# One-hot marks padded to 128 rows, and the fourth layer of a graph network rebuilt on them, its maximum in sets of four banks

## The chip, the cores and the metric

The kernel runs on one core of a Trainium2 chip. The metric is the device time of one execution in microseconds (us). The engines are TensorE (PE; its weight loads PEld), VectorE (DVE), ScalarE (ACT), GpSimd (POOL) and SyncE (SP), which here only issues DMAs.

## The reference

Four layers over a graph of 3125 nodes and 103125 edges (`src`, `dst`), with 64 features per node. Each layer computes `x = x + f(relu(layernorm(x)))`. The layers are a three-step mean aggregation (SAGE), an attention layer with one head (GATv2), ten steps of a normalised sum (APPNP), and an attention layer with four heads, which the change rebuilds:

```
xw = (x @ W).reshape(n, 4, 64)
alpha = a_src[src2] + a_dst[dst2] + a_edge        # each (edges, 4)
alpha = where(alpha >= 0, alpha, 0.2 * alpha)
amax = segment_max(alpha, dst2)
ae = exp(alpha - amax[dst2])
attn = ae / segment_sum(ae, dst2)[dst2]
agg = segment_sum(xw[src2] * attn, dst2)
```

Here `src2` and `dst2` are the edges and one loop per node; `a_edge` comes from 16 attributes of each edge, and a loop's attributes are the mean over the edges that enter its node. The layer ends in a projection, an ELU, a residual and a layer norm.

## The kernel before

Nodes lie in 25 chunks of 125 (`LO` = 125 partitions, `CH` = 25 chunks). The edges are first sorted on the chip, by source and destination chunk, into 1504 tiles of 128 slots, so that all edges of a tile have one source chunk and one destination chunk; empty slots are marked. Four tiles with one destination chunk are a group: 376 groups (`NG`), 94 halves of 4 groups (`NH`), 47 double halves (`IT`). Each edge pass is a hardware loop over groups, of 4 (`KG`) or 8 (`KT`) groups an iteration. The order of the work is written out by hand; engines wait for each other by semaphores, and stages stand behind barriers. At each half `chunks_of` (L561) loads the chunk numbers into registers, on PE and on DVE, one load of 4 or 16 numbers.

A gather is a matmul with a one-hot matrix (125 x 128) as weights and the chunk's node values as moving operand; the values are split in three bf16 parts that add up to fp32, and DVE adds the parts when it reads PSUM. A sum over edges is a matmul with the one-hot the other way round (128 x 125). There are two ways to make a one-hot.

*Marks* (`Marks`, L658ff). For each edge three rows per side stand in DRAM (the number within the chunk and its square in two parts). SP loads them for a half into rows 0 to 5 of an SBUF tile of 8 rows that was filled with ones. A matmul of these with `g.axis` (8 rows) gives 1 - (a - b)^2, and ScalarE's Relu of it is the one-hot. `Hots.spread` (L1130) makes two 512-column matmuls per group (source and destination side), `Hots.compare` (L1137) the two Relus. The build of edge counts (L739), layer two's maximum (L1377) and layer two's sum (L1477) use marks too. With the axis scaled by -FAR, the same matmul masks foreign edges for a maximum.

*Rows* (`Rows`, L1597ff), in layer four. A matmul spreads a row of slot numbers over the partitions (94 rows of weights, L1611), ScalarE copies it out of PSUM (L1621), and DVE compares it with the partition number (L1625). The one-hot the other way round is made on DVE (L1625ff) for the attributes and on ScalarE (`ColumnHots`, L580 and L585) in the sum.

The stages that the change touches, in order: `build_counts`. Layer two: `gat2_score` (gathers L1214 and L1217 of 198 columns, eight a group; DVE adds the parts, L1260; ScalarE, GpSimd and DVE bend and weigh, L1235, L1189, L1267; SP writes the gathered values to DRAM, the stash), `turn_stacked` (L1292, transposes the scores into rows, part and rest stacked in one of 128), `raise_maxima` (L1338, one bank of PSUM of eight per group: a marks matmul and a score-row matmul of 512 columns each, one reduction over 512, L1405, and a maximum into the destination's cell, L1395), `gat2_sum` (L1414). Layer four (`layer_gat`, L2133): `score_pass` (gathers of 12 columns, L1684; sums the edge attributes with fp32 one-hots, L1665), `empty_scores` (L2362), `turn_scores` (L1062), `max_pass` (L1758: for each group and head a mask matmul L1785 and two row matmuls L1788 into one of four banks, and a reduction over 512, L1830), `sum_pass` (L1839: per tile three gathers of h L1880 and one of the maxima L1876 into one bank, subtraction L1984, exponential L1934, four scalings L1957 of 256 elements, an fp32 matmul of 260 columns L1893 in two passes, an addition L1969). `run_up` is a row of 18 matmuls without use for the result, ahead of a loop.

## Time and profile before

| | |
|---|---|
| median of 3 runs | 9385.84 us (9382.46 to 9389.43) |
| the profiled execution's own time | 9387.89 us |
| its span | 9386.1 us |
| PE busy | 7540.5 us (80%) |
| PEld busy | 5202.2 us (55%) |
| DVE busy | 5511.0 us (59%) |
| ACT busy | 3411.6 us (36%) |
| POOL busy | 1445.1 us (15%) |

The span is the execution from its first to its last instruction. Busy times of engines overlap, so that they don't add up to it. The granted clock is a share of TensorE's full speed: 0.50 is its level of 1.2 GHz and 1.00 that of 2.4 GHz. In the timeline a line is one instruction or several alike, with the time at which the first begins and how long they take together; "[1.10 <-PE ...]" is the engine's idle time before it and what ended it. Since an instruction's end overlaps the next one's start, the distance of starts is the pace.

### The profile page before, as it was taken

How to read it: one execution, taken by the hardware profiler on the slowest of the kernel's cores; microseconds unless marked ns; L12 is line 12 of the kernel's file. 1: busy time of each engine (PE TensorE's matmuls, PEld its weight loads, DVE VectorE, ACT ScalarE, POOL GpSimd, SP SyncE). 2: the span in 40 equal slices, each digit the busy share in tenths (PEclk: the TensorE clock that was granted, in tenths of full speed). 3: DMA queues.
4: the chain of work that ended last, by engine and by line, in shares of the span. 5: the costliest groups of instructions: out<-in, count | busy, mean ns of one | idle time of the engine just before them, and what ended most of it. 6: DMA issues, size and time to landing. Idle time of an engine off the chain costs nothing. (4 is left out here: it accounts for less than half of the span.)

```text
span 9386.1 us, 187631 instructions
## 1 busy us (share of the span) xinstructions
PE 7540.5 (80%) x46504; PEld 5202.2 (55%) x46505; DVE 5511.0 (59%) x17878; ACT 3411.6 (36%) x7766; POOL 1445.1 (15%) x1976
## 2 busy tenths in 40 slices
PE   1554542777668999999995997999899999999996
PEld 0433331444544444324774995888766665666664
DVE  6555554555325555563114445666699998777775
ACT  2100000444404555203770002343322224788884
POOL 0777774000002222100000000000000000000000
PEclk9999999555665555557997995555599999999997
DMA  1000001000201111001333000000000000000000
GB/s 62 3 3 3 3 3 36 3 3 3 84 2 46 53 54 53 24 5 48 92 89 84 2 2 21 0 0 0 0 0 0 0 0 0 0 0 0 0 0 4
DMA packets 147280, 183.71 MB, mean 20 GB/s; under 512 B 40165, under 2 KB 140893, under 8 KB 145403
## 3 DMA queue, kind: packets, MB, share of 16 engines
q1 hardware_dynamic: 119638, 173.93, 6.2%
q0 software_dynamic: 27520, 8.06, 1.3%
q8 instruction: 90, 1.47, 0.1%
q14 instruction: 32, 0.25, 0.0%
HBM read 100.36 MB, written 80.60 MB: 19 GB/s over the span
## 5 line engine op out<-in xcount | busy, mean ns | idle before, releaser
L501 POOL DMA_INDIRECT slots<-place_stage,place_stage_i x825 | 983.8, 1192 | 359.9 <-issue 357.3
L1830 DVE TENSOR_REDUCE gat_max_group_top<-gat_max_ps_m 125x1 f32<-125x512 f32 x1504 | 960.9, 688 | 1.6 <-PE gat_max_ps_m L1788 1.6
L1788 PE MATMUL gat_max_ps_m<-gat_rows_rows,g_ident_b 94*125 94x512 bf16 x3008 | 897.1, 379 | 0.0
L1893 PE MATMUL gat_sum_ps_y<-gat_sum_y,gat_sum_oh 128*125 128x260 f32 x3016 | 786.5, 405 | 76.9 <-DVE gat_sum_y L1957 64.0
L1665 PEld LDWEIGHTS gat_score_ps_a<-gat_attr_attr,gat_score_oh 128*125 128x125 f32 x3016 | 723.8, 331 | 138.0 <-issue 103.0
L1957 DVE TENSOR_TENSOR gat_sum_y<-gat_sum_ps_x,gat_sum_y 128x256 f32<-128x256 f32 x1504 | 566.2, 418 | 210.1 <-ACT gat_sum_y L1934 209.6
L1260 DVE TENSOR_REDUCE gat_score_z<-gat_score_ps_x 128x264 f32<-128x792 f32 x376 | 369.6, 983 | 489.7 <-PE gat_score_ps_x L1217 489.7
L1893 PEld LDWEIGHTS gat_sum_ps_y<-gat_sum_y,gat_sum_oh 128*125 128x125 f32 x3016 | 550.1, 192 | 192.6 <-DVE gat_sum_y L1957 106.3
L1621 ACT ACTIVATE gat_score_wide<-gat_score_ps_row 125x512 bf16<-125x512 f32 x758 | 411.3, 594 | 630.9 <-PE gat_score_ps_row L1611 630.3
L1665 PE MATMUL gat_score_ps_a<-gat_attr_attr,gat_score_oh 128*125 x3016 | 633.0, 333 | 0.0
L779 DVE TENSOR_TENSOR first_counts<-first_counts,build_blk 125x125 f32 x1504 | 430.8, 286 | 340.3 <-PE build_blk L747 136.4
L1137 ACT ACTIVATE gat_score_hot<-gat_score_ps_apart 125x512 bf16<-125x512 f32 x752 | 408.1, 594 | 514.8 <-PE gat_score_ps_apart L1130 514.7
L1019 PE MATMUL prop_acc<-prop_parts,second_counts 125*125 125x192 bf16 x6250 | 531.1, 249 | 69.1 <-DMA second_counts<-countsd 46.6
L392 PE MATMUL place_ps_t<-g_ident_b,place_oh_d 125*25 125x125 bf16 x832 | 124.0, 304 | 565.8 <-DVE place_oh_d L426 565.8
L1785 PE MATMUL gat_max_ps_m<-gat_max_hot,g_off_diag 125*125 125x512 bf16 x1504 | 571.8, 380 | 0.0
L1019 PEld LDWEIGHTS prop_acc<-prop_parts,second_counts 125*125 125x125 f16 x6250 | 529.0, 139 | 71.2 <-issue 46.8
L723 ACT ACTIVATE build_oh<-build_ps_a 128x1000 bf16<-128x1000 f32 x376 | 377.2, 1004 | 489.7 <-PE build_ps_a L739 489.7
L1214 PE MATMUL gat_score_ps_x<-gat_l_parts,gat_score_hot 125*128 x1504 | 499.2, 363 | 62.3 <-ACT gat_score_hot L1137 62.3
L1788 PEld LDWEIGHTS gat_max_ps_m<-gat_rows_rows,g_ident_b 94*125 x3008 | 411.0, 137 | 233.6 <-issue 1.4
L1621 ACT ACTIVATE gat_max_wide<-gat_max_ps_row 125x512 bf16<-125x512 f32 x379 | 226.4, 597 | 842.2 <-PE gat_max_ps_row L1611 842.2
L415 ACT ACTIVATE place_oh_t<-place_ps_t 25x500 f32<-25x500 bf16 x208 | 120.0, 577 | 1105.0 <-PE place_ps_t L392 1105.0
L1217 PE MATMUL gat_score_ps_x<-gat_r_parts,gat_score_hot 125*128 x1504 | 508.8, 370 | 0.0
(430 smaller groups left out, 14500.1 us busy)
## 6 DMA issues: line engine op xcount, KB each, us to landing
stash<-gat_score_z SPq DMA_DIRECT2D x376, 132.0 KB, 1.7
gat_sum_z<-stash SPq DMA_DIRECT2D x376, 132.0 KB, 2.1
countsd<-first_counts SPq DMA_DIRECT2D x1, 17089.8 KB
second_counts<-countsd SPq DMA_DIRECT2D x1, 17089.8 KB
slots<-place_stage,place_stage_i POOLq DMA_INDIRECT x825, 2.6
load_recs<-slots SPq DMA_DIRECT2D x2, 4512.0 KB, 14.8
sort_attrs<-in_edge_attr_dram SPq DMA_DIRECT2D x1, 6445.3 KB
slots<-decode_empty POOLq DMA_DIRECT2D x1, 4512.0 KB, 71.7
```

The costliest lines, as they stand in the source:

```text
L501: pool.indirect_dma_start(out=rows, out_offset=bass.IndirectOffsetOnAxis(stage_i[:, half, t:t + 1], 0), in_=stage[:, half, t, :], in_offse ...
L779: v.tensor_tensor(cells, cells, blk[k % 4][:, t * LO:(t + 1) * LO], ALU.add).then_inc(added, 1)
L1019: mm = pe.matmul(acc[cd % B][:, 0:3 * D], counts[:, (cs * CH + cd) * LO:(cs * CH + cd + 1) * LO], parts[k][:, cs, :], start=(cs == 0), sto ...
L1214: pe.matmul(out, hots.hot[0][k % HOT][:, e], l_parts[:, bass.ds(cs, 1), :].rearrange("p a f -> p (a f)"), start=True, stop=False)
L1217: mm = pe.matmul(out, hots.hot[1][k % HOT][:, e], r_parts[:, bass.ds(cd, 1), :].rearrange("p a f -> p (a f)"), start=False, stop=True)
L1621: act.activation(self.wide[s][b][:, :], self.ps[s][0:LO, :], ACT.Copy).then_inc(self.copied, 1)
L1665: mm = pe.matmul(ps_a[b][:, 0:A], oh[b][:, t, 0:LO], attr[:, bass.ds(col + t, 1), :].rearrange("p a h -> p (a h)"), start=(t == 0), stop=( ...
L1785: pe.matmul(bank[:, :], g.off_diag[0:LO, 0:LO], dst_rows.hot[0][k][:, :], start=True, stop=False)
L1788: mm = pe.matmul(bank[:, :].rearrange("p (u e) -> p u e", u=GRP), one, rows[:, k * GRP:(k + 1) * GRP, h, part, :], start=False, stop=(part ...
L1830: v.tensor_reduce(group_top[b][:, h:h + 1], ps_m[(k * H + h) % 4][:, :], AX_X, ALU.max).then_inc(reduced, 1)
L1893: mm = pe.matmul(ps_y[b][:, 0:M], oh[b][:, t, 0:LO], y[b][:, t, :], start=(t == 0), stop=(t == GRP - 1))
L1957: return v.tensor_tensor(y[b][:, t:t + w, 0:H * D].rearrange("p t (h f) -> p t h f", h=H), ps_x[b][:, t * D:(t + w) * D].rearrange("p (t a ...
```

## The change

`Marks.rows` and `g.axis` grow from 8 to 128 rows. GpSimd clears the axis before its 8 rows are loaded, so that rows 8 to 127 of it are zero; the marks have ones there; SP's loads are still 6 rows. In `turn_stacked` the clearing of the padding gets a semaphore of its own, and it now serves layer four too, with four heads.

Layer four is built like layer two. `gat_score` replaces `score_pass`: the one-hots come from marks (`Hots`, and four matmuls of 125 columns a group for the other way round, with one Relu of 500); a source gather has 204 columns, three parts of h (64) and of a_src (4); a destination gather of 12 columns adds a_dst onto the same places; the attribute sums are bf16 matmuls of 12 columns, of attributes that are split beforehand. DVE adds the parts (4 x 68 x 3 elements), adds the edge's attributes to the four scores, and adds the attribute sums to their cell. SP writes z (h and a_src + a_dst of each edge) to the DRAM tensor `stash_h`. The bend by 0.2 is done once at the end for all scores. GpSimd only fills marks. Each PE iteration of 8 groups makes for group n first the loads (where n is a multiple of 4), then the gathers of n, then the columns and spreads of n + 2.

`raise_four` replaces `max_pass`: eight matmuls of 512 columns fill a set of four banks (two sets fill PSUM); ScalarE copies the upper 256 of each bank to SBUF; DVE takes the maximum of the lower 256 with the copy into `pair`, and reduces `pair` over 256; there is no `run_up`.

`gat_sum` replaces `sum_pass`: z comes back from DRAM, eight groups ahead; PE makes a destination spread of 512 columns, four column matmuls of 125, four of 12 columns for the maxima, and the fp32 sums as before. ScalarE makes two Relus (512 and 500) and the exponential. DVE adds the parts of the maxima, subtracts, scales four times and adds. `load3`, `turn3`, `Rows`, `ColumnHots`, `score_pass`, `max_pass`, `sum_pass`, `turn_scores` and `empty_scores` go; before the scores of layer four, all records (`recs`) are loaded and their attributes split in three.

The diff, cut to its core; of the removed functions, whose text stands above, only the calls are shown, and the indentation is halved:

```diff
+      @block.gpsimd
+      def _(pool):
+        pool.memset(g.axis[:, :, :, :], 0.0).then_inc(axis_clear, 1)
...
-        sp.dma_start(g.axis[:, :, :, :], g.axis_dram).then_inc(out, 16)
+        sp.wait_ge(axis_clear, 1)
+        sp.dma_start(g.axis[0:KM, :, :, :], g.axis_dram).then_inc(out, 16)
...
-    self.rows = [st.sb(f"marks{h}", [KM, SPAN], BF16) for h in range(2)]
+    self.rows = [st.sb(f"marks{h}", [P, SPAN], BF16) for h in range(2)]
...
       def _(pool):
-        pool.memset(part[:, :, :, :, IT:P // 2], 0.0).then_inc(split, 1)
+        pool.memset(part[:, :, :, :, IT:P // 2], 0.0).then_inc(emptied, 1)
...
+        pe.wait_ge(emptied, 1)
-          pe.wait_ge(split, h + 2)
+          pe.wait_ge(split, h + 1)
...
+def raise_four(nc, g, name, rows, top):
+  H, SIDE = HEADS, GRP * P // 2
...
+    aside = [st.sb(f"aside{k}", [LO, H, SIDE], F32) for k in range(2)]
+    pair = [st.sb(f"pair{k}", [LO, H, SIDE], F32) for k in range(2)]
+    ps_m = [st.ps(f"ps_m{k}", [LO, H, 512], F32) for k in range(2)]
...
+        pe.sem_inc(paired, 2)
+        with pe.Fori(0, IT) as i:
+          one = g.pick[:, bass.ds(i, 1)].to_broadcast([P, LO])
+          for k in range(KT):
+            if k % GH == 0:
+              pe.wait_ge(marks.loaded[k // GH], i * 16 + 16)
+            pe.wait_ge(paired, i * KT + k + 1)
+            for h in range(H):
+              pe.matmul(ps_m[k % 2][:, h, :], g.axis[:, 1, 1, :], marks.group(k // GH, k % GH),
+                   start=True, stop=False)
+              mm = pe.matmul(ps_m[k % 2][:, h, :], one, rows[:, h, k * GRP * P:(k + 1) * GRP * P],
+                     start=False, stop=True)
+            mm.then_inc(masked, 1)
+      @block.scalar
+      def _(act):
+        with act.Fori(0, IT) as i:
+          for k in range(KT):
+            n = i * KT + k
+            act.wait_ge(masked, n + 1)
+            act.wait_ge(paired, n + 1)
+            act.activation(aside[k % 2][:, :, :], ps_m[k % 2][:, :, SIDE:], ACT.Copy).then_inc(copied, 1)
...
+        with v.Fori(0, IT) as i:
+          for k in range(KT):
+            n, b = i * KT + k, k % 2
+            if k % GH == 0:
+              chunk = chunks_of(nc, v, where[:, GH - 1:], i * 2 + k // GH, GH)
+            v.wait_ge(copied, n + 1)
+            v.wait_ge(reduced, n + 1)
+            v.tensor_tensor(pair[b][:, :, :], ps_m[b][:, :, 0:SIDE], aside[b][:, :, :], ALU.max
+                    ).then_inc(paired, 1)
+            raise_top(n, chunk[k % GH], 1 - b)
+            v.wait_ge(paired, n + 3)
+            v.wait_ge(raised, n + 2)
+            v.tensor_reduce(group_top[b][:, :], pair[b][:, :, :], AX_X, ALU.max).then_inc(reduced, 1)
...
+def gat_score(nc, g, l_parts, d_parts, recs, attr_parts, attr_sum, scores):
...
+  W = 3 * D3
+  ROOM = 256
...
+    oh = [st.sb(f"oh{k}", [P, GRP, LO], BF16) for k in range(4)]
+    z = [st.sb(f"z{k}", [P, GRP, D3], F32) for k in range(KT)]
...
+    SUMS = 2 * ROOM - 2 * A3
...
+          pe.wait_ge(hot_col, m + 1)
           for t in range(GRP):
...
+            mm = pe.matmul(ps_o[k % 2][:, t * LO:(t + 1) * LO], marks.tile(h, q, t), g.axis[:, 0, 1, :],
+                   start=True, stop=True)
+          mm.then_inc(apart_col, 1)
+        def ahead(half, m, k):
+          columns(half, m, k)
+          hots.spread(pe, half, m, k)
+        def gather(i, n, k, chunk, cd):
...
+          for t in range(GRP):
+            out = ps_x[k % 2][:, t * ROOM:t * ROOM + W]
+            e = slice(t * P, (t + 1) * P)
+            pe.matmul(out, hots.hot[0][k % HOT][:, e],
+                 l_parts[:, bass.ds(chunk[(k % GH) * GRP + t], 1), :].rearrange("p a f -> p (a f)"),
+                 start=True, stop=False)
+            pe.matmul(out.rearrange("p (s f) -> p s f", s=3)[:, :, D:D3], hots.hot[1][k % HOT][:, e],
+                 d_parts[:, bass.ds(cd, 1), :].rearrange("p a (s h) -> p (a s) h", s=3),
+                 start=False, stop=True)
+          pe.wait_ge(hot_col, n + 3)
+          for t in range(GRP):
+            mm = pe.matmul(ps_x[k % 2][0:LO, SUMS:SUMS + A3], oh[k % 4][:, t, :],
+                   attr_parts[:, bass.ds(n * GRP + t, 1), :].rearrange("p a f -> p (a f)"),
                    start=(t == 0), stop=(t == GRP - 1))
...
+          mm.then_inc(gathered, 1)
...
+            act.wait_ge(apart_col, n + 1)
+            act.wait_ge(gathered, n + 1)
+            act.activation(oh[k % 4][:, :, :].rearrange("p t l -> p (t l)"), ps_o[k % 2][:, 0:GRP * LO],
+                   ACT.Relu).then_inc(hot_col, 1)
+            hots.compare(act, n, k, gathered)
...
+        def collect(i, n, k):
+          v.wait_ge(gathered, n + HOT + 1)
...
+          v.tensor_reduce(z[k][:, :, :],
+                  ps_x[k % 2][:, :].rearrange("p (t x) -> p t x", t=GRP)[:, :, 0:W]
+                  .rearrange("p t (s f) -> p t f s", s=3), AX_X, ALU.add).then_inc(used, 1)
+        def score(n, k):
...
+          v.tensor_tensor(scores[:, bass.ds(n * GRP, GRP), :], z[k][:, :, D:D3],
+                  recs[:, bass.ds(n * GRP, GRP), 2:REC], ALU.add).then_inc(scored, 1)
+        def add_attr(n, k, chunk):
...
+          v.tensor_tensor(cell, cell, ps_x[k % 2][0:LO, SUMS:SUMS + A3], ALU.add).then_inc(attr_added, 1)
...
+            add_attr(n, k, chunk[k % GH])
+            collect(i, n, k)
+            score(n, k)
...
+        v.scalar_tensor_tensor(out=scores[:, :, :], in0=scores[:, :, :], scalar=0.2, in1=scores[:, :, :],
+                   op0=ALU.mult, op1=ALU.max).then_inc(scored, 1)
...
+def gat_sum(nc, g, scores, top_parts, total):
...
+    z = [st.sb(f"z{k}", [P, GRP, D3], F32) for k in range(RING)]
...
+    def load_z(sp, n, k):
+      sp.dma_start(z[k][:, :, :].rearrange("p t f -> p (t f)"),
+             g.stash_h[bass.ds(n, 1), :, :].rearrange("a p f -> p (a f)")).then_inc(z_in[k], 16)
...
+        def ahead(half, m, k):
...
+            pe.wait_ge(hot_row, m)
+          pe.matmul(ps_r[:, :], g.axis[:, 0, 1, :], marks.group(h, q), start=True, stop=True).then_inc(spread, 1)
...
+            pe.wait_ge(hot_col, m - 1)
+          for t in range(GRP):
+            mm = pe.matmul(ps_o[k % 2][:, t * LO:(t + 1) * LO], marks.tile(h, q, t), g.axis[:, 0, 1, :],
+                   start=True, stop=True)
+          mm.then_inc(apart_col, 1)
+        def tops(m, k, cd):
+          pe.wait_ge(hot_row, m + 1)
+          pe.wait_ge(collected, m + 1)
+          for t in range(GRP):
+            mm = pe.matmul(ps_b[k % 2][:, t * A3:(t + 1) * A3], hot[k % 4][:, t * P:(t + 1) * P],
+                   top_parts[:, bass.ds(cd, 1), :].rearrange("p a f -> p (a f)"),
+                   start=True, stop=True)
...
+        def collect(n, k):
+          pe.wait_ge(hot_col, n + 1)
...
+          for t in range(GRP):
+            mm = pe.matmul(ps_y[k % 2][:, 0:M], oh[k % 4][:, t, :], y[k % 2][:, t, :],
+                   start=(t == 0), stop=(t == GRP - 1))
...
+        def step(i, to, last):
...
+              if m % GH == 0:
+                to = chunks_of(nc, pe, dsts_pe, i * 2 + m // GH, GH)
+              tops(i * KT + m, m, to[m % GH])
...
+              ahead(i * 2 + (m + 1) // GH, i * KT + m + 1, m + 1)
...
+        def hots(m, k):
+          act.wait_ge(spread, m + 1)
...
+          act.activation(hot[k % 4][:, :], ps_r[:, :], ACT.Relu).then_inc(hot_row, 1)
...
+          act.activation(oh[k % 4][:, :, :].rearrange("p t l -> p (t l)"), ps_o[k % 2][:, 0:GRP * LO], ACT.Relu
+                 ).then_inc(hot_col, 1)
+        def weigh(n, k):
+          act.wait_ge(lowered, n + 1)
+          act.wait_ge(summed, n + 1)
+          act.activation(y[k % 2][:, :, H * D:M], below[k % 2][:, :, :], ACT.Exp).then_inc(weighed, 1)
...
+            weigh(i * KT + k, k)
...
+              hots(i * KT + k + 3, k + 3)
...
+        def part_sum(m, k):
+          v.wait_ge(topped, m + 5)
...
+          v.tensor_reduce(below[k % 2][:, :, :].rearrange("p t h -> p (t h)"),
+                  ps_b[k % 2][:, 0:GRP * A3].rearrange("p (t s h) -> p t h s", t=GRP, s=3),
+                  AX_X, ALU.add).then_inc(collected, 1)
+        def lower(m, k):
+          v.wait_ge(collected, m + 3)
+          v.tensor_tensor(below[k % 2][:, :, :], scores[:, bass.ds(m * GRP, GRP), :], below[k % 2][:, :, :],
+                  ALU.subtract).then_inc(lowered, 1)
...
+        def scale(k, t, w):
+            y[k % 2][:, t:t + w, 0:H * D].rearrange("p t (h f) -> p t h f", h=H),
+            z[k][:, t:t + w, 0:D].rearrange("p t (a f) -> p t a f", a=1).to_broadcast([P, w, H, D]),
+            y[k % 2][:, t:t + w, H * D:M].rearrange("p t (h a) -> p t h a", a=1).to_broadcast([P, w, H, D]),
             ALU.mult)
...
+          v.tensor_tensor(cell, cell, ps_y[k % 2][:, 0:M], ALU.add).then_inc(added, 1)
...
+              part_sum(n + 1, k + 1)
+            v.wait_ge(weighed, n + 1)
+            v.wait_ge(z_in[k], i * 16 + 16)
+            v.wait_ge(summed, n + 1)
+            scale(k, 0, 1)
+            scale(k, 1, 1)
...
+              lower(n + 1, k + 1)
+            scale(k, 2, 1)
+            scale(k, 3, 1).then_inc(scaled, 1)
...
+              if k == 0:
+                before = chunks_of(nc, v, dsts_pe, i * KT - 1, 1, 1)
+                add(n - 1, k + 1, before[0])
+              else:
+                add(n - 1, k + 1, chunk[(k - 1) % GH])
...
+              chunk = chunks_of(nc, v, dsts_pe, i * 2 + k // GH, GH)
...
+            done(v.tensor_copy(hx[:, :, D:D3], a_sd[:, :, 0:H]))
+            split3(v, done, hx[:, :, :], l_parts[:, :, :].rearrange("p c (s f) -> p c s f", s=3),
+               rest[:, :, :])
+            split3(v, done, a_sd[:, :, H:2 * H], d_parts[:, :, :].rearrange("p c (s h) -> p c s h", s=3),
+               rest4[:, :, :])
...
+            split3(v, done, recs[:, :, 2:REC], attr_parts[:, :, :].rearrange("p n (s h) -> p n s h", s=3),
+               rest_a[:, :, :])
+      gat_score(nc, g, l_parts, d_parts, recs, attr_parts, attr_sum, scores)
...
-      rows = s2.sb("rows", [NI, U, H, 2, P], BF16)
-      turn_scores(nc, g, "gat_turn", H, scores, rows)
-      max_pass(nc, g, "gat_max", H, rows, top)
+      rows = s2.sb("rows", [P, H, 2 * HALF * P], BF16)
+      turn_stacked(nc, g, "gat_turn", H, scores, rows)
+      raise_four(nc, g, "gat_max", rows, top)
...
-    sum_pass(nc, g, "gat_sum", H, scores, top_parts, h_parts, slots, total)
+    gat_sum(nc, g, scores, top_parts, total)
...
-    g.axis = st.sb("axis", [KM, 2, 2, LO], BF16)
+    g.axis = st.sb("axis", [P, 2, 2, LO], BF16)
...
+    g.stash_h = nc.dram_tensor("stash_h", (NG, P, GRP * D3), F32, kind="Internal").ap()
```

## Rows read from the trace of the kernel before

**Rows 1.** Busy us of each engine, granted clock, DMA share, GB/s, in eight stages.

```profile
1590.00:2397.00 807.00, 614.89 (x3022) 346.28 (x3023) 463.60 (x1491) 377.19 (x376) 24.43 (x2) 0.51 0.01 3
2850.00:3843.00 993.00, 927.91 (x3755) 490.80 (x3752) 519.09 (x1126) 519.49 (x1122) 271.67 (x376) 0.50 0.16 54
3868.00:4327.00 459.00, 459.00 (x752) 133.20 (x751) 284.02 (x749) 0.00 (x0) 0.00 (x0) 0.50 0.02 5
4351.00:4931.00 580.00, 579.52 (x4877) 432.89 (x4874) 105.68 (x376) 422.63 (x1492) 0.00 (x0) 1.00 0.34 90
...
5738.00:6760.00 1022.00, 1019.45 (x6772) 866.90 (x6768) 705.14 (x3761) 408.03 (x752) 70.36 (x375) 0.50 0.00 0
6760.00:6814.00 54.00, 25.49 (x129) 22.46 (x129) 23.75 (x16) 18.98 (x32) 0.00 (x0) 0.50 0.00 0
6814.00:7883.00 1069.00, 1065.32 (x4891) 649.26 (x4890) 1035.51 (x2259) 226.38 (x379) 0.00 (x0) 1.00 0.00 0
7898.00:9276.00 1378.00, 1253.47 (x9785) 918.78 (x9784) 979.67 (x3385) 1099.26 (x3010) 69.88 (x375) 0.97 0.00 0
```

**Rows 2.** The timeline in layer two's score stage: start, us, engine, instruction, idle before.

```profile
3000.06 0.35 PE L1214 MATMUL gat_score_ps_x<-gat_l_parts,gat_score_hot 125*128 x1
...
3001.19 0.37 PE L1217 MATMUL gat_score_ps_x<-gat_r_parts,gat_score_hot 125*128 x1
...
3001.49 1.11 PE L1130 MATMUL gat_score_ps_apart<-gat_score_marks,g_axis 8*125 8x512 bf16 x2
...
3002.21 1.08 ACT L1137 ACTIVATE gat_score_hot<-gat_score_ps_apart 125x512 bf16<-125x512 f32 x2 [1.08 <-PE gat_score_ps_apart L1130]
...
3002.53 0.35 PE L1214 MATMUL gat_score_ps_x<-gat_l_parts,gat_score_hot 125*128 x1
...
3003.18 0.42 ACT L1235 ACTIVATE gat_score_bent<-gat_score_z 128x256 f32<-128x256 f32 x1
...
3005.65 0.10 PEld L1214 LDWEIGHTS gat_score_ps_x<-gat_l_parts,gat_score_hot 125*128 125x128 bf16 x1 [1.40 <-issue]
```

**Rows 3.** The timeline of DVE in layer two's maximum.

```profile
4103.26 0.69 DVE L1405 TENSOR_REDUCE gat_max_group_top<-gat_max_ps_m 125x1 f32<-125x512 f32 x1 [1.10 <-PE gat_max_ps_m L1379]
...
4104.05 0.69 DVE L1405 TENSOR_REDUCE gat_max_group_top<-gat_max_ps_m 125x1 f32<-125x512 f32 x1
```

**Rows 4.** The timeline of DVE in the build stage.

```profile
2000.11 3.29 DVE L779 TENSOR_TENSOR first_counts<-first_counts,build_blk 125x125 f32 x8
```

**Rows 5.** The timeline of TensorE in layer four's score stage.

```profile
6752.34 0.36 PE L1684 MATMUL gat_score_ps_x<-gat_a_parts,gat_score_hot 125*128 x8
```

**Rows 6.** The timeline of layer two's turn, ScalarE.

```profile
3851.10 1.08 ACT L1334 ACTIVATE gat_rows<-gat_turn_turned 128x512 bf16<-128x512 bf16 x2 [9.40 <-PE gat_turn_turned L1324]
...
3852.40 1.09 ACT L1334 ACTIVATE gat_rows<-gat_turn_turned 128x512 bf16<-128x512 bf16 x2 [0.21 <-PE gat_turn_turned L1324]
```

**Rows 7.** DVE's timeline in layer four's maximum; then groups (busy us, mean ns).

```profile
7877.29 1.88 DVE L1830 TENSOR_REDUCE gat_max_group_top<-gat_max_ps_m 125x1 f32<-125x512 f32 x3
...
L463 DVE TENSOR_TENSOR place_prod<-sort_attrs,sort_wh 125x512 f32<-125x512 f32 x104 | 72.0, 692 | 14.9
...
L723 ACT ACTIVATE build_oh<-build_ps_a 128x1000 bf16<-128x1000 f32 x376 | 377.2, 1004 | 489.7 <-PE build_ps_a L739 489.7
```

**Rows 8.** The timeline of layer four's sum: TensorE, its weight loads, DVE.

```profile
8504.71 2.02 PE L1893 MATMUL gat_sum_ps_y<-gat_sum_y,gat_sum_oh 128*125 128x260 f32 x8
8506.56 0.38 PE L1611 MATMUL gat_sum_ps_row<-gat_row_src,g_ident_b 94*128 94x512 bf16 x1
...
8504.71 1.61 PEld L1893 LDWEIGHTS gat_sum_ps_y<-gat_sum_y,gat_sum_oh 128*125 128x125 f32 x8 [0.20 <-DVE gat_sum_y L1957]
...
8504.67 0.21 DVE L1979 TENSOR_REDUCE gat_sum_below<-gat_sum_ps_x 128x16 f32<-128x48 f32 x1
...
8506.46 1.09 DVE L1957 TENSOR_TENSOR gat_sum_y<-gat_sum_ps_x,gat_sum_y 128x256 f32<-128x256 f32 x3 [0.91 <-ACT gat_sum_y L1934]
```

680 lines of the change are left out of this document (241 added, 439 removed).

## The prediction

> **What bounds the kernel now.** I read the stretches of each stage first [rows 1], because the engine shares of the page average over stages with different limits. The rows of that view are, in order: the count of edges per block pair ("build"), layer two's scores, maximum and sum, and layer four's scores, turn, maximum and sum. TensorE is busy nearly all of five of them (927.91 of 993 us, 459.00 of 459, 579.52 of 580, 1019.45 of 1022, 1065.32 of 1069), and two columns tell why it is slow in some: the granted clock is 0.50 (1.2 GHz) in both score stages and in layer two's maximum, and 1.00 or 0.97 (2.4 GHz) in both sums and in layer four's maximum. So a busy engine isn't sufficient for the higher level. What the stages at 0.50 have beside this is much time in matmuls of few rows: a pair of marks matmuls of 8 rows takes 1.11 us of a group of 2.47 [rows 2] (the gathers beside them have 125 rows), and in layer two's maximum every second matmul is one. Layer four's maximum, at 1.00, has 94 and 125 rows throughout. I take it that 8 rows give the clock nearly nothing to see and that 128 will. Layer four's scores (0.50) have fp32 matmuls of four columns, which the change drops.
>
> Then the rhythm inside each stage, from the timeline. Layer two's score group starts at 3000.06 and the next at 3002.53, 2.47 us later; every fourth also loads registers, and the next start is 3.12 later, with 1.40 us of waiting for issue [rows 2]. Its eighth gather starts at 3001.19, seven steps of 0.16 after the first, and the marks at 3001.49, 0.30 later: 0.14 lost. From the marks to the next gather it is 1.04, where 2 x 512 columns at 1.2 GHz are 0.853: 0.19 lost. Both losses stand where the rows go from 125 to 8 and back.
>
> **The change, part by part.** The marks and their axis grow from 8 to 128 rows (the added axis rows are zero), layer four is built again after layer two's pattern, and its maximum works on sets of four banks. Each term is the stage after less its stretch of [rows 1].
>
> A. *Layer two's scores, 993.* If the clock stays low, only the two losses go: 2.47 - 0.33 = 2.14, say 2.17 us, 376 groups, plus 94 x 0.65 for the loads: 880 (-113). If it rises, TensorE's 2.17 halves to about 1.1 and ScalarE is next: 1.08 + 0.42 less overlap, 1.45 [rows 2]; DVE's 519.09 us over 376 groups are 1.38 [rows 1]. Four groups and an exposed load of 1.45 (the 1.40 of the row) are 7.25 us, x 94 = 681 (-312). A load gap leaves TensorE idle for over a microsecond and may pull the clock down each time. I take a mix, 765, **-228** (ends -113 and -312).
>
> B. *Layer two's maximum, 459.* DVE's reductions follow each other by 0.79 and one in four waits 1.10 [rows 3]: 4 x 0.79 + 1.10 = 4.26 per four groups, x 94 = 400. TensorE needs 4 x 0.853 = 3.41 for them even at 1.2 GHz once the losses at the switches are gone, so it is no longer the limit: **-59** (ends 0 and -75).
>
> C. *Layer two's sum, 580*, runs at 1.00 and keeps a matmul of 3 rows between full ones, so the number of switches stays: **0** (+-15).
>
> D. *Build, 807.* Its additions run 8 in 3.29 us [rows 4], about 0.43 apart; sixteen and a gap of 1.5 are 8.4 us per four groups, x 94 = 790, so DVE sets the time, and faster marks hide behind it: **-5** (0 to -15).
>
> E. *Before layer four's scores* the slot transposes go and a load of all records and three splits of 6016 elements come; the edge attributes were loaded before as well. **0** (+-15).
>
> F. *Layer four's scores, 1022.* A group now has 2 marks matmuls of 512 columns, 4 of 125, 4 gathers of 204, and 8 of 12 columns. At 1.2 GHz: 1024 + 500 + 816 + 96 = 2436 columns, 2.03 us, and some 0.45 for the small ones, which are addressed by register and wait for comparisons, so I price them above the eight in 0.36 us of [rows 5]: 2.5. Four and a load remainder of 0.55 are 10.5, x 94 = 990. At 2.4 GHz ScalarE is the limit, 1.08 for the two comparisons [rows 2] and half of that for the third: 1.62, taken 1.75; loads stand in front of the gather with one group less of cover than in layer two, so 1.40 plus a refill of 0.7: 9.1 x 94 = 855. I take the middle, a little to the low clock because of that gap: 945, **-77** (ends -32 and -167). The stash of z by SP, 139 KB a group, is the size that layer two already writes in a group of 2.47 us.
>
> G. *Turn and ends, 54.* 32 copies at 0.65 (pairs start 1.30 apart [rows 6]) are 20.8, and 6.5 to fill; the one late bend of 6016 elements 6.5, own scores 3; a pass over empty slots goes. 39: **-15**.
>
> H. *Layer four's maximum, 1069.* Now DVE's four reductions of 512 stand 0.60 apart (three in 1.88), four and a comparison and a raise per group. The change has a pair maximum of 1024 elements with one operand in PSUM. The nearest row is the 512-element tensor-tensor at 692 ns: less a fixed 0.15, it is 1.06 per thousand, so 1.24 for 1024. One reduction of 1024: the same slope as [rows 7], 1.23. The raise is hidden for the most part: 2.43 with overlaps. ScalarE copies 1024 at the 1004 ns of 1000 elements [rows 7], beside it. TensorE has 8 matmuls of 512 columns, 1.71 us at 2.4 GHz. A set's own round is 1.71 + 1.05 + 1.24 and some 0.15 of signals, 4.15, over two sets 2.08, below DVE's 2.43. Four and 0.3 for loads are 10.0, x 94 = 940, and 8 at the start: **-120**. Ends: at 2.1 a group, 880 (-190); if the clock falls, TensorE needs 8 x 0.427 = 3.41 x 376 = 1283 (+214). There is no run of matmuls ahead of the loop any more, so that the stage must rise out of the turn's 0.50 by itself; I think it does, since at 1.2 GHz TensorE would be without a pause.
>
> I. *Layer four's sum, 1378*, goes from 3.67 a group. Kept are the eight fp32 matmuls with 260 columns, 1.85 from 8504.71 to 8506.56 [rows 8]. The twelve gathers of h go (z is read back), and there are 4 of 12 columns (0.11 from [rows 5] at the doubled clock, with a margin), one marks matmul of 512 (0.21) and four of 125 (0.21): 2.4 us. DVE has four scalings of 0.33 (three in 1.09), the addition 0.34, the sum of parts 0.21 and one more of 0.17: 2.04. ScalarE loses squares and two wide copies and has 512 + 500 elements and an exponential, 1.3. TensorE's 2.4 with 0.15 for loads and waits, 2.55 x 376 + 15 = 975: **-403**. Ends: DVE's pace plus waits, 2.3 a group (-503), and 2.95, where the new chain from parts over exponential to scaling is exposed once a group (-250).
>
> The sum: -228 - 59 - 5 - 77 - 15 - 120 - 403 = -907 on the profiled execution's own 9387.89 us (span 9386.1), which is 2 us over the median of the runs, 9385.84. So **8480 us**.
>
> The Trainium skill, "TensorE: Matmul & The Clock Gate", in "Part 1: The HAM clock gate", tells of a throttle that is released by how busy TensorE has recently been, and says nothing of rows. The trace doesn't agree: 0.50 at 927.91 busy of 993, 1.00 at 1065.32 of 1069 [rows 1]. By that rule padding would leave each clock as it is; this is rival 2. The same page, "Part 3: Packing small matmuls", says that a weight load overlaps running matmuls only if it goes to other rows of the array. By that, 128-row marks would put their weight loads in the open. The trace again doesn't bear it out: the eight weight loads of 128 rows, 1.61 us in all, begin with the eight matmuls, 2.02 us, and lie beside them [rows 8]; by the rule A alone would be dearer by two weight loads of some 0.10 a group, 75 us, and the total 8555. The sum stands without that cost.
>
> **The rivals.**
> 1. Both score stages keep 2.4 GHz throughout: A gives 681 and F 855, together 174 less: 8306. For it: TensorE is loaded 60% even with the gaps. Against: the gap of some 1.4 us in every four groups. Chance 0.15.
> 2. The clock follows busy time or something else that padding doesn't change. Scores stay low (880 and 990, +160 against my terms), the rest as forecast: 8640. For it: no row shows an 8-row stage with other rows. Chance 0.08.
> 3. Zero rows count for nothing to the clock. Scores low as in 2, and layer four's maximum falls to 1.2 GHz because half of its matmuls are marks: 1283 against 949, +334: 8640 + 334 = 8974. Layer four's sum keeps its clock by the fp32 matmuls, as now. Chance 0.08.
> 4. The slower side: as 3, and the sum falls too. Its eight fp32 matmuls take twice 1.85, the rest twice 0.53 and the losses at switches: about 4.43 a group and 1665 in all, +690 on my 975: 9664. It decides when the sum's group passes 3.69 us, since 8974 + 376 x (3.69 - 2.55) = 9403, 0.2% above before. For it: in the low stages eight rows or padded rows have their share of the time. Against: 1.85 of 2.55 us is full-height fp32, at 0.97 now. Chance 0.04.
> 5. The change isn't faster where it says: the pair maximum adds a step (a copy, a maximum over halves, then a reduction) to a DVE that was already the limit with 1035.51 of 1069; at 3.41 a group this is H's upper end and lands at 8814. Chance 0.05.
>
> **How the numbers follow.** The forecast holds 0.60, with an own range of 8330 to 8700 (A and F together -95 to +150, I -60 to +110, H -50 to +60, not all at once). 1 to 5 hold 0.40 in all. The range 8250 to 8760 takes in 1 and 2 and leaves out 3, 4 and 5. All but 4 are faster by over 0.2% (about what a measurement of this kernel can tell from no change); within 0.2% only an accident of 4 lands: 0.95, 0.01, 0.04.
>
> **What would show it.** A and F: granted clock over 0.6 in both score stages, group starts 1.5 to 2.2 apart, and the losses of 0.14 and 0.19 gone. B: about 400 us with DVE the busy one. H: 2.5 a group, DVE over 90%, clock 1.00. I: about 2.55 a group, TensorE over 90%. Wrong are the reasons if both score stages show 0.50 (2 or 3), if layer four's maximum shows 0.50 (3), or if its group is over 2.7 at full clock (the pair maximum is dearer than its elements).

## The result, and the profile after

The changed kernel takes 8441.84 us (median of 4 runs, 8439.07 to 8443.78); the kernel before took 9384.78 us in runs beside it. The ratio is 0.8994, with a 95% interval of 0.8979 to 0.901. The forecast was 8480 with 8250 to 8760. The span fell from 9386.1 to 8439.0 us, by 947.

The lengths below run from the first to the last TensorE or DVE instruction of a stage's function, those of the sequencers included, so that they hold its start and end and are some us longer than the stretches of [rows 1]. Where a clock is given with such a length, it is the mean over that length.

| step | stage | before | after | change | forecast |
|---|---|---|---|---|---|
| A | layer two's scores | 1009.0 | 751.1 | -258 | -228 |
| B | layer two's maximum | 472.4 | 395.2 | -77 | -59 |
| C | layer two's sum | 598.9 | 585.1 | -14 | 0 |
| D | build | 820.3 | 820.1 | 0 | -5 |
| E | up to layer four's scores | 98.1 | 94.1 | -4 | 0 |
| F | layer four's scores | 1034.4 | 978.3 | -56 | -77 |
| G | from there to its maximum | 53.5 | 35.6 | -18 | -15 |
| H | layer four's maximum | 1069.4 | 938.0 | -131 | -120 |
| I | layer four's sum | 1383.8 | 999.4 | -384 | -403 |

F contains the late bend of 6.5 us that the forecast had counted in G. What is missing to 947 lies in a few us between stages.

The stretches of the changed kernel that answer to [rows 1] (busy us of PE, PEld, DVE, ACT, POOL; granted clock, DMA share, GB/s):

```profile
1590.00:2397.00 807.00, 573.63 (x3026) 354.65 (x3026) 462.64 (x1491) 376.94 (x376) 24.11 (x2) 0.51 0.01 3
2846.00:3578.00 732.00, 535.80 (x3751) 367.49 (x3750) 497.63 (x1115) 498.56 (x1120) 270.00 (x373) 0.93 0.21 72
3607.00:3982.00 375.00, 256.95 (x751) 80.74 (x749) 278.56 (x736) 0.00 (x0) 0.00 (x0) 0.91 0.02 6
4012.00:4575.00 563.00, 563.00 (x4850) 416.92 (x4848) 104.79 (x373) 420.00 (x1488) 0.00 (x0) 1.00 0.34 92
5382.00:6334.00 952.00, 793.63 (x6730) 604.98 (x6729) 492.83 (x1119) 583.55 (x1119) 0.00 (x0) 0.76 0.16 57
6340.00:6387.00 47.00, 17.22 (x128) 11.11 (x128) 30.03 (x19) 17.39 (x32) 7.49 (x3) 0.50 0.01 4
6392.00:7315.00 923.00, 727.16 (x2999) 378.02 (x2997) 901.09 (x1123) 382.89 (x375) 0.00 (x0) 1.00 0.01 2
7342.00:8318.00 976.00, 920.13 (x6314) 722.19 (x6315) 738.15 (x2598) 436.88 (x1113) 0.00 (x0) 1.00 0.20 55
```

The clock comes first: layer two's scores and maximum went from 0.50 to 0.93 and 0.91, layer four's scores from 0.50 to 0.76, and its maximum stayed at 1.00. In layer two's scores TensorE is busy for 535.80 of 732 us where it was for 927.91 of 993: no longer the limit there. DVE limits layer four's maximum (901.09 of 923), as forecast.

Layer two's scores in the timeline of the changed kernel, TensorE with one weight load (PEld), and then ScalarE; these answer to [rows 2]:

```profile
3200.66 0.25 PE L1153 MATMUL gat_score_ps_x<-gat_l_parts,gat_score_hot 125*128 x1
...
3201.34 0.87 PE L1069 MATMUL gat_score_ps_apart<-gat_score_marks,g_axis 128*125 128x512 bf16 x2
3202.07 0.26 PE L1153 MATMUL gat_score_ps_x<-gat_l_parts,gat_score_hot 125*128 x1
...
3203.38 0.26 PE L1153 MATMUL gat_score_ps_x<-gat_l_parts,gat_score_hot 125*128 x1
...
3204.15 0.68 PE L1069 MATMUL gat_score_ps_apart<-gat_score_marks,g_axis 128*125 128x512 bf16 x2
3207.13 0.26 PE L1153 MATMUL gat_score_ps_x<-gat_l_parts,gat_score_hot 125*128 x1 [2.30 <-issue]
3207.13 0.10 PEld L1153 LDWEIGHTS gat_score_ps_x<-gat_l_parts,gat_score_hot 125*128 125x128 bf16 x1 [2.59 <-issue]
...
3200.64 1.09 ACT L1076 ACTIVATE gat_score_hot<-gat_score_ps_apart 125x512 bf16<-125x512 f32 x2 [1.90 <-PE gat_score_ps_apart L1069]
...
3201.92 1.09 ACT L1076 ACTIVATE gat_score_hot<-gat_score_ps_apart 125x512 bf16<-125x512 f32 x2
```

Groups start 1.41 and 1.31 us apart here, and the ScalarE rows 1.28, where it was 2.47; over the whole stage the groups without register loads take 1.43 us in the mean, and those with them 3.54. In front of these, the matmuls stand idle for 2.30 us (0.58 in the same place before) and the weight loads for 2.59 (1.40 before [rows 2]).

Layer four's maximum, groups and timeline of DVE; they answer to [rows 7]:

```profile
L1438 DVE TENSOR_REDUCE gat_max_group_top<-gat_max_pair 125x4 f32<-125x1024 f32 x376 | 458.8, 1220 | 0.0
L1433 DVE TENSOR_TENSOR gat_max_pair<-gat_max_ps_m,gat_max_aside 125x1024 f32<-125x1024 f32 x376 | 457.4, 1217 | 31.6 <-DVE gat_max_group_top L1438 21.2 <-ACT gat_max_aside L1409 10.4
...
6900.27 1.22 DVE L1433 TENSOR_TENSOR gat_max_pair<-gat_max_ps_m,gat_max_aside 125x1024 f32<-125x1024 f32 x1
6901.40 0.15 DVE L1424 TENSOR_TENSOR gat_top<-gat_top,gat_max_group_top 125x4 f32 x1
6901.52 1.22 DVE L1438 TENSOR_REDUCE gat_max_group_top<-gat_max_pair 125x4 f32<-125x1024 f32 x1
6902.66 1.21 DVE L1433 TENSOR_TENSOR gat_max_pair<-gat_max_ps_m,gat_max_aside 125x1024 f32<-125x1024 f32 x1
```

The pair maximum costs 1217 ns (forecast 1.24 us) and the reduction 1220 (1.23); a group is 2.39 us.

### The profile page after: what moved, and what is told of

It reads as the page before. It is cut to its first block and busy times, and to the rows that moved or that the text cites. A ratio compares the mean times of both kernels' runs of the same rounds, so it can differ in the third digit from the quotient of the medians.

```text
span 8439.0 us, 163109 instructions
## 1 busy us (share of the span) xinstructions
PE 5996.8 (71%) x41177; PEld 4288.8 (51%) x41178; DVE 4936.9 (59%) x13348; ACT 3060.1 (36%) x6239; POOL 1320.3 (16%) x1232
## 5 line engine op out<-in xcount | busy, mean ns | idle before, releaser
L1076 ACT ACTIVATE gat_score_hot<-gat_score_ps_apart 125x512 bf16<-125x512 f32 x1504 | 814.9, 598 | 277.8 <-PE gat_score_ps_apart L1069 277.3
L1396 PE MATMUL gat_max_ps_m<-gat_max_marks,g_axis 128*125 128x512 bf16 x1504 | 590.5, 393 | 202.9 <-DVE gat_max_pair L1433 195.8
L1951 DVE TENSOR_TENSOR gat_sum_y<-gat_sum_z,gat_sum_y 128x256 f32<-128x256 f32 x1504 | 568.7, 419 | 231.6 <-ACT gat_sum_y L1917 231.6
L1069 PE MATMUL gat_score_ps_apart<-gat_score_marks,g_axis 128*125 128x512 bf16 x1504 | 583.4, 463 | 43.7 <-DMA gat_score_marks<-marks 38.0
L1409 ACT ACTIVATE gat_max_aside<-gat_max_ps_m 125x1024 f32<-125x1024 f32 x376 | 384.7, 1023 | 550.5 <-PE gat_max_ps_m L1398 550.5
L1398 PE MATMUL gat_max_ps_m<-gat_rows_rows,g_pick 128*125 128x512 bf16 x1504 | 571.7, 380 | 0.0
L1557 ACT ACTIVATE gat_sum_hot<-gat_sum_ps_t,gat_scores 128x125 f32<-128x125 f32 x1504 | 424.6, 366 | 152.6 <-PE gat_sum_ps_t L1507 152.5
L1433 DVE TENSOR_TENSOR gat_max_pair<-gat_max_ps_m,gat_max_aside 125x1024 f32<-125x1024 f32 x376 | 457.4, 1217 | 31.6 <-DVE gat_max_group_top L1438 21.2
L1438 DVE TENSOR_REDUCE gat_max_group_top<-gat_max_pair 125x4 f32<-125x1024 f32 x376 | 458.8, 1220 | 0.0
L724 PE MATMUL build_ps_a<-g_axis,build_marks 128*128 128x250 bf16 x1504 | 389.3, 413 | 61.6 <-DMA build_marks<-marks 61.6
```

The costliest lines, as they stand in the source:

```text
L1069: pe.matmul(self.ps[s][:, :], self.g.axis[:, 0, s, :], self.marks.group(h, q), start=True, stop=True).then_inc(self.apart, 1)
L1076: act.activation(self.hot[s][k % HOT][:, :], self.ps[s][:, :], ACT.Relu).then_inc(self.ready, 1)
L1396: pe.matmul(ps_m[k % 2][:, h, :], g.axis[:, 1, 1, :], marks.group(k // GH, k % GH), start=True, stop=False)
L1398: mm = pe.matmul(ps_m[k % 2][:, h, :], one, rows[:, h, k * GRP * P:(k + 1) * GRP * P], start=False, stop=True)
L1433: v.tensor_tensor(pair[b][:, :, :], ps_m[b][:, :, 0:SIDE], aside[b][:, :, :], ALU.max).then_inc(paired, 1)
L1438: v.tensor_reduce(group_top[b][:, :], pair[b][:, :, :], AX_X, ALU.max).then_inc(reduced, 1)
```

## The experiments

### Eight rows of marks again

```diff
-        return self.rows[h][:, q * GRP * P:(q + 1) * GRP * P]
+        return self.rows[h][0:8, q * GRP * P:(q + 1) * GRP * P]
...
-                            pe.matmul(ps_m[k % 2][:, h, :], g.axis[:, 1, 1, :], ...
+                            pe.matmul(ps_m[k % 2][:, h, :], g.axis[0:8, 1, 1, :], ...
```

and so for every marks matmul.

> The changed kernel, but every matmul of marks again takes 8 rows of marks and axis (the values are the same). Theory C: a matmul of 8 rows gives the clock next to nothing, and each step from full rows to 8 and back loses 0.14 to 0.19 us. Then layer two's scores go back to about 993 us at a clock of 0.50, its maximum to 459, its sum to 589. Layer four's scores, now 958, come to about 1090 at 0.50. Layer four's maximum, now 932 at 1.00, is four times layer two's pair of matmuls, 4 x 1.22 us a group, up to 1835 at 0.50. Layer four's sum gains 50. In all about 9870 us. Rival S: only the switches cost, the clock is set by something else and stays as it is in the changed kernel: about 60 us each in three score and maximum stages, 8620 to 8680 in all, clocks over 0.75.

Measured: 9829.92 us, ratio to before 1.0475 (1.0457 to 1.0492): the rebuilt kernel without the padding is slower than the kernel before. The stages: layer two's scores 1008.7, its maximum 470.9, its sum 597.6; layer four's scores 1082.7, its maximum 1854.8, its sum 1018.9. The windows of layer two's scores and layer four's maximum:

```profile
2850.00:3838.00 988.00, 924.92 (x3732) 489.02 (x3730) 515.20 (x1118) 516.86 (x1119) 270.89 (x375) 0.50 0.16 54
...
6838.00:8686.00 1848.00, 1844.97 (x3008) 534.75 (x3008) 930.42 (x1126) 384.65 (x376) 0.00 (x0) 0.50 0.00 1
```

Theory C holds in every stage but one (layer four's sum took 20 us more, not 50), rival S falls. Of the 1388 us between this run and the changed kernel 917 lie in layer four's maximum.

### Padding alone, in the kernel before

```diff
-        self.rows = [st.sb(f"marks{h}", [KM, SPAN], BF16) for h in range(2)]
+        self.rows = [st.sb(f"marks{h}", [P, SPAN], BF16) for h in range(2)]
...
-        g.axis = st.sb("axis", [KM, 2, 2, LO], BF16)
+        g.axis = st.sb("axis", [P, 2, 2, LO], BF16)
```

(As in the change, GpSimd clears the axis first.)

> The kernel before with nothing but the padding of marks and axis to 128 rows; layer four is untouched. Theory C: all that the changed kernel wins in layer two comes from this, 257 in the scores, 77 in the maximum, 14 in the sum: 9385 - 348 = 9037 us, clock of the scores 0.93. Rival S: the clocks stay at 0.50 and only the switches go: 880 and 400 in the two stages, 9385 - 172 = 9213 us.

Measured: 9038.00 us, ratio 0.963 (0.9614 to 0.9646). That is theory C's sum, and rival S's 9213 falls. Layer two's stages are 751.4, 394.8 and 584.9 us, those of the changed kernel, with clocks of 0.93 and 0.90; layer four's are as before. So 346 of the 943 us come from the padding in layer two, and 596 from the rebuilt layer four, which needs the padding itself.

### 32, 64 and 66 rows

The same edit with 32, 64 and 66 in place of 8.

> The changed kernel with marks and axis of 32 rows in all matmuls. Theory C with rows counted in proportion: 32 rows are a quarter of full height, the score stages are at or near 0.50, layer two's scores between 880 and 993 us, layer four's maximum falls to a low clock too and takes over 1283. Rival B: the clock and the switches go by blocks of rows of which 8 already fill one: every stage as with 8 rows, layer two's scores 993.

> The same with 64 rows. Theory C in proportion: clocks between those of 8 and of 128 rows; layer two's scores 740 to 900 us, layer four's maximum between 932 and 1283. Rival F: only full height (all four quarters of the rows) counts, or only it spares the switch: as with 32 rows.

> The changed kernel with 66 rows of marks and axis in all matmuls, two more than in the run with 64, where layer four's maximum stood at 1855 us and a clock of 0.50. Rival F2: the loss at each switch comes from a step in height between 64 and 65 rows, and the stalls of the switches are what keeps the clock down: without them all is as with 128 rows, 8442 us, clocks 0.93 and 1.00. Theory C in proportion: the switches go, but the clock counts half the rows; layer two's scores lie between 880 (low) and 751, layer four's maximum may fall to 1283 at 0.50; 8500 to 9000 us.

Measured: 9827.42, 9810.27 and 8615.14 us, in one run each. With 32 rows every stage is within 3 us of the run with 8, as rival B said; theory C's ranges leave room for that too. With 64 rows both theory C in proportion and rival F missed: layer four's maximum stayed at 1854.8 us and 0.50, above C's 1283, but layer two's scores took 958.4 us at a clock of 0.63, below the 1008.7 of 8 and 32 rows and above C's 900. The matmul pairs of layer four's maximum show what the heights up to 64 have in common, in the timelines of the runs with 8, 64 and 66 rows:

```profile
7000.01 0.68 PE L1396 MATMUL gat_max_ps_m<-gat_max_marks,g_axis 8*125 8x512 bf16 x1
7000.62 0.69 PE L1398 MATMUL gat_max_ps_m<-gat_rows_rows,g_pick 128*125 128x512 bf16 x1
```

```profile
7000.17 0.69 PE L1398 MATMUL gat_max_ps_m<-gat_rows_rows,g_pick 128*125 128x512 bf16 x1
7000.79 0.68 PE L1396 MATMUL gat_max_ps_m<-gat_max_marks,g_axis 64*125 64x512 bf16 x1
```

```profile
6999.65 0.38 PE L1398 MATMUL gat_max_ps_m<-gat_rows_rows,g_pick 128*125 128x512 bf16 x1
6999.87 0.38 PE L1396 MATMUL gat_max_ps_m<-gat_max_marks,g_axis 66*125 66x512 bf16 x1
```

With 8, 32 and 64 rows beside 128 every matmul of 512 columns starts 0.61 us after the last, against 0.427 for 512 columns at 1.2 GHz: 0.19 us lost each time, whatever the small height. With 66 rows it is 0.22 us at 2.4 GHz with nothing lost, and in layer two's maximum of that run, at 1.2 GHz, 0.43:

```profile
3900.18 0.63 PE L1320 MATMUL gat_max_ps_m<-gat_rows,g_pick 128*125 128x512 bf16 x1
3900.61 0.63 PE L1318 MATMUL gat_max_ps_m<-gat_max_marks,g_axis 66*125 66x512 bf16 x1
```

So there is a step between 64 and 66 rows, as rival F2 says. Layer two's sum shows a second one. Each of its groups has a matmul of 3 rows, four of marks, and full ones of 128 rows. The runs with 8 and with 64 rows:

```profile
4501.11 0.38 PE L1503 MATMUL gat_sum_ps_t<-gat_top_rows,gat_sum_ones 3*128 x1
4501.34 0.38 PE L1507 MATMUL gat_sum_ps_t<-g_axis,gat_sum_marks 8*128 8x125 bf16 x4
```

```profile
4501.49 0.38 PE L1503 MATMUL gat_sum_ps_t<-gat_top_rows,gat_sum_ones 3*128 x1
4501.81 0.40 PE L1507 MATMUL gat_sum_ps_t<-g_axis,gat_sum_marks 64*128 64x125 bf16 x4
```

From the 3 rows to the marks it is 0.22 us (median) with marks of 8 or 32 rows and 0.31 with 64, 66 or 128; from the marks to the full matmuls it is 0.14 or 0.15 with 8, 32 or 64 rows and 0.06 with 66 or 128, and to the second full matmul another 0.16 where it is 0.11. So at 2.4 GHz the step from 3 rows costs 0.09 us and the one from the marks 0.14 (in two parts), and 64 rows pay both. The former in 376 groups is most of the 39 us by which this stage is longer with 64 rows (636.8 us) than with 8 (597.6). The Trainium skill, "TensorEngine Tiling (Array Packing)", "Key Properties", says that a change of tiling mode drains the engine, and the modes that the page lists have 32, 64 or 128 rows. The trace agrees: 3 rows stand beside 8 or 32 without a loss, 64 rows lose beside 3 and beside 128, and 66 beside 128 do not.

The second half of F2 holds in one stage and falls in three, by the windows of the runs with 64 rows (layer two's scores) and with 66 rows (layer two's scores and maximum, layer four's scores and maximum):

```profile
2850.00:3790.00 940.00, 815.33 (x3746) 448.88 (x3744) 515.51 (x1119) 517.40 (x1121) 270.38 (x375) 0.63 0.16 56
```

```profile
2850.00:3690.00 840.00, 644.47 (x3736) 459.72 (x3735) 509.64 (x1118) 505.96 (x1120) 271.26 (x375) 0.77 0.18 63
3718.00:4099.00 381.00, 334.43 (x752) 131.54 (x750) 282.83 (x747) 0.00 (x0) 0.00 (x0) 0.53 0.02 6
5495.00:6515.00 1020.00, 951.17 (x6745) 709.83 (x6742) 498.12 (x1129) 585.09 (x1122) 0.00 (x0) 0.50 0.15 54
6562.00:7491.00 929.00, 737.63 (x3008) 380.99 (x3008) 903.26 (x1126) 385.10 (x376) 0.00 (x0) 1.00 0.01 2
```

Two rows more take layer four's maximum from 0.50 to 1.00 and from 1854.8 to 937.8 us, its length with 128 rows: there the steps held the clock down, and not the height. Whether they do it by the time that they lose or otherwise, no run separates. In the other three stages the instructions and their order are those of 128 rows, there is no loss between marks and full matmuls, and yet the clocks are lower (0.77, 0.53 and 0.50 against 0.93, 0.91 and 0.76) and the two score stages longer, 859.4 and 1039.7 us against 751.1 and 978.3. The height of the marks is thus a second effect besides the steps. Layer two's scores show it with steps too: 32 and 64 rows take them alike, and the clock is 0.50 and 0.63. The run with 66 rows is a single one, but the clock isn't chance: in the eight kernels with 128 rows layer two's maximum has 0.87 to 0.91 over its length, and this one 0.53. Layer two's maximum takes 396.3 us at 0.53 and 395.2 at 0.91: there only the steps mattered for the time.

### Zeros in the padded marks

```diff
-            eng.memset(self.rows[h][:, :], 1.0).then_inc(self.ones_set, 1)
+            eng.memset(self.rows[h][:, :], 0.0).then_inc(self.ones_set, 1)
+            eng.wait_ge(self.ones_set, 2 * h + 1)
+            eng.memset(self.rows[h][0:KM, :], 1.0).then_inc(self.ones_set, 1)
```

and SP waits for four fills in place of two.

> The changed kernel with rows 8 to 127 of the marks filled with zeros instead of ones (the axis rows are zero there anyway, so that the values are the same; GpSimd fills each tile twice). Theory C: the clock counts rows that are used, whatever stands in them: 8442 to 8450 us, the same clocks. Rival Z: it follows the data that moves through the array: the score stages and layer four's maximum fall to 0.50, 8800 us or more.

Measured: 8468.68 us in one run. Layer two's and four's scores are 753.1 and 982.3 us at 0.93 and 0.75, layer four's maximum 941.4 at 0.99, and the changed kernel has the same three clocks over these lengths. So theory C holds in the clocks: ones and zeros in rows whose axis is zero are the same to it, and rival Z falls. The total is 19 us above the expected range: the two further fills by GpSimd take 1.79 us each ahead of each of seven stages, 25 of the 27 us.

### Eight banks, one reduction each, in layer four's maximum

```diff
-            raise_four(nc, g, "gat_max", rows, top)
+            raise_maxima(nc, g, "gat_max", H, rows, top)
```

> The changed kernel, with layer four's maximum done by layer two's function for four heads: eight banks used one after the other, one reduction over 512 by head straight from PSUM, no copy and no pair. Theory D: the pair maximum (1024 elements) and the reduction after it (1024) read as many elements as four reductions over 512, so the trick saves only fixed costs; four reductions 0.60 apart and the raise are 2.5 to 2.6 us a group against 2.47 with pairs: stage 950 to 980 instead of 938, in all 8455 to 8485 us. Rival H: the sets of four banks are where the gain against the kernel before (1069) came from: 2.75 a group or more, 1040 and over, in all 8545 us or more.

Measured: 8444.98 us, ratio to before 0.8998 (0.8983 to 0.9013), the changed kernel's time within the noise; the stage is 940.6 us against 938.0. The window; DVE is the limit here too (922.83 of 925):

```profile
6392.00:7317.00 925.00, 915.32 (x3014) 288.84 (x3013) 922.83 (x1873) 0.00 (x0) 0.00 (x0) 1.00 0.01 2
```

Theory D holds, rival H falls, and the saving of the pairs is smaller than D said: 3 us. The copy by ScalarE, the pair maximum and the one reduction over 256 bring nothing over four plain reductions.

### The chunk numbers one group at a time

```diff
-                        if k % GH == 0:
-                            chunk = chunks_of(nc, pe, where, i * 2 + k // GH, HALF)
-                            to = chunks_of(nc, pe, dsts, i * 2 + k // GH, GH)
+                        chunk = chunks_of(nc, pe, where, i * KT + k, GRP)
+                        to = chunks_of(nc, pe, dsts, i * KT + k, 1)
```

and so in both score stages.

> The changed kernel, with the chunk numbers of both score stages loaded for one group at a time (4 and 1) instead of 16 and 4 in front of every fourth group. Theory L: the hole of about 2.3 us in every four groups is those loads in TensorE's own stream (1.34 and 0.34 us and the loop's branch); cut in four they lie beside the matmuls in the queue, the hole goes and the clock stays at 1.00. Layer two's scores then go from 751 to about 630 us and layer four's from 978 to about 860: 8200 us. Rival W: the hole is a wait for the comparisons or for the marks and stays: 8442. Rival Q: TensorE's sequencer is the limit throughout, at 0.124 us an address, so that more and smaller loads cost more: over 8442.

Measured: 8556.16 us, ratio to before 0.9116 (0.9101 to 0.9131), 114 us over the changed kernel: layer two's scores 810.9, layer four's 1027.6. Theory L fails in its price, and rival Q's direction holds. The clock did what L said in layer two's scores (0.98) but hardly moved in layer four's (0.77 for 0.76):

```profile
2850.00:3642.00 792.00, 528.35 (x3748) 325.44 (x3746) 516.00 (x1116) 518.08 (x1120) 270.96 (x374) 0.98 0.19 67
5445.00:6452.00 1007.00, 880.38 (x6754) 593.36 (x6752) 496.91 (x1128) 585.50 (x1122) 0.00 (x0) 0.77 0.15 54
```

What the loads take in TensorE's sequencer, in the changed kernel and here (both score stages; minimum, median and maximum in ns):

```profile
L561 PEldq TENSOR_LOAD <-gat_score_where x188: 1102/1288/1367, 2840.8 to 6328.8; - x188
L561 PEldq TENSOR_LOAD <-gat_score_dsts x188: 329/334/569, 2842.2 to 6330.1; - x188
...
L561 PEldq TENSOR_LOAD <-gat_score_where x752: 327/333/592, 2844.4 to 6447.7; - x188
L561 PEldq TENSOR_LOAD <-gat_score_dsts x752: 306/310/555, 2845.1 to 6448.1; - x188
```

A load of one number takes 0.31 us, one of four mostly 0.33, and one of sixteen 1.10 to 1.37. In layer two's scores the means add up to 2.99 us in four groups for eight loads, where two took 1.66.

### ScalarE's order in layer four's sum

In the changed kernel, DVE waits for the exponential (L1917), which stands in ScalarE's queue behind a one-hot of a later group (L1911); DVE and ScalarE in the timeline, and DVE's group:

```profile
7802.95 0.58 ACT L1911 ACTIVATE gat_sum_oh<-gat_sum_ps_o 128x500 f32<-128x500 f32 x1
...
7803.42 0.22 ACT L1917 ACTIVATE gat_sum_y<-gat_sum_below 128x16 f32<-128x16 f32 x1
...
7803.84 0.76 DVE L1951 TENSOR_TENSOR gat_sum_y<-gat_sum_z,gat_sum_y 128x256 f32<-128x256 f32 x2 [0.84 <-ACT gat_sum_y L1917]
...
L1951 DVE TENSOR_TENSOR gat_sum_y<-gat_sum_z,gat_sum_y 128x256 f32<-128x256 f32 x1504 | 568.7, 419 | 231.6 <-ACT gat_sum_y L1917 231.6
```

```diff
-                        if not (last and k + 3 >= KT):
-                            hots(i * KT + k + 3, k + 3)
+                        if not (last and k + 2 >= KT):
+                            hots(i * KT + k + 2, k + 2)
...
-                for m in range(3):
+                for m in range(2):
                     hots(m, m)
```

> The changed kernel, with ScalarE's order in layer four's sum changed: the exponential of group n comes ahead of the one-hots of n + 2 instead of behind those of n + 2 and ahead of those of n + 3. Theory E: the groups go 2.40 and 2.80 us in turn because the exponential stands behind a one-hot that waits for TensorE, and DVE waits for it (231.6 us in all); without that all groups are 2.40 and only the loads stay: stage 999 to about 930, in all 8375 us. Rival T: TensorE alone sets the pace (920.13 of 976 us busy) and nothing changes: 8442.

Measured: 8348.89 us, ratio to before 0.8894 (0.8879 to 0.8909), 93 us under the changed kernel; the stage is 907.5 us. The same group of DVE and the stretch now:

```profile
L1951 DVE TENSOR_TENSOR gat_sum_y<-gat_sum_z,gat_sum_y 128x256 f32<-128x256 f32 x1504 | 567.2, 419 | 3.2
...
7342.00:8232.00 890.00, 890.00 (x6343) 717.57 (x6341) 751.93 (x2611) 480.64 (x1117) 0.00 (x0) 1.00 0.21 60
```

Theory E holds, with 93 us where it said 67, and rival T falls. The wait is gone from the profile; now TensorE is busy all the time (890.00 of 890), with the groups at 2.38 us.

### Both, and then a better mix

> The edits of the two runs before it together. If both hold, they add, since they touch different stages: about 8130 us.

Measured: 8464.07 us, ratio 0.9018 (0.9003 to 0.9033). The expected 8130 rested on theory L's gain and fell with it, but the two measured effects add: 8441.84 + 114 - 93 = 8463.

The last version keeps ScalarE's order and loads only the source chunks group by group:

```diff
-                        if k % GH == 0:
-                            chunk = chunks_of(nc, pe, where, i * 2 + k // GH, HALF)
-                            to = chunks_of(nc, pe, dsts, i * 2 + k // GH, GH)
+                        chunk = chunks_of(nc, pe, where, i * KT + k, GRP)
+                        if k % GH == 0:
+                            to = chunks_of(nc, pe, dsts, i * 2 + k // GH, GH)
```

> ScalarE's order of the run before, and in the score stages the source chunks loaded for one group at a time (4 numbers) while the destination chunks stay at 4 numbers for four groups. In the run with 4 and 1 numbers for every group, a load of 1 number took 0.31 us and one of 4 took 0.33 to 0.58, where one of 16 takes 1.1 to 1.34: a load has a fixed part, and that run paid it eight times in four groups. Here it is paid five times: TensorE's sequencer needs about 1.06 + 0.5 us a group and 0.7 once in four, 6.8 us where the changed kernel has 7.8. Theory L2: layer two's scores 751 to about 660 to 700 us, layer four's 978 to 900 to 950; with the sum's order in all 8230 to 8310. Rival Q: each load stops the sequencer while no work is queued, so that the sum of the holes is no smaller: 8349 or more.

Measured: 8232.72 us (8230.95 to 8234.58), ratio to before 0.877 (0.8755 to 0.8784), 209 us under the changed kernel: faster than both. Layer two's scores are 686.5 us, layer four's 924.1, its sum 906.2:

```profile
2850.00:3518.00 668.00, 516.30 (x3753) 321.98 (x3751) 511.20 (x1115) 518.54 (x1120) 269.94 (x373) 1.00 0.23 79
5324.00:6226.00 902.00, 788.67 (x6741) 547.79 (x6739) 496.78 (x1127) 584.84 (x1122) 0.00 (x0) 0.91 0.17 61
```

Theory L2 holds with both stages in its bounds: the groups with both loads take 2.5 us in layer two's scores in the mean, where those with loads took 3.54, the clock stays up (1.00 and 0.91), and there are five loads in four groups, not eight. The loads themselves are no shorter than in the changed kernel, 1.85 us in four groups against 1.66; what is gained is that they no longer stand in one place.

## Why the prediction was right, point by point

*The mechanism* stood: marks of 8 rows hold down the clock, and the steps between 8 rows and full height cost 0.14 to 0.19 us each at 1.2 GHz. What the prediction didn't see is that the two are linked. The run with 66 rows has no such steps and 1.00 in layer four's maximum, where 64 rows have 0.50; in the three other stages the height by itself lowers the clock. Rivals 2 and 3 fall with the clocks of the stretches after; rival 3's picture, layer four's maximum at 0.50, is what the kernel does with 8 rows, and worse than it said (1855 us instead of 1283), because the losses at the steps come on top. Rival 1 is half right in its clocks, 0.93 in layer two's scores and 0.76 in layer four's, but not in its time: with the measured 258 us off its 993 the first stage is at 735, where it had 681. Rivals 4 and 5 did not occur. Rival 4's own sum was wrong: twice 1.85 and twice 0.53 are 4.76 us a group, not 4.43, before any loss at a step.

*A* came out 30 us better than its 765 because two errors offset each other, which is luck in its size. A group with loads takes 3.54 us, where 1.45 and the exposed load of 1.45 made 2.90: 60 us more in 94 of them. The forecast's 1.45 was the idle time of the weight loads in a stage at the low clock; at the high clock it became 2.59. Against this, the clock holds more often than the mix of 765 assumed, which had put 84 us on it. 1.43 is the group of the forecast (1.45). *B*: the wait at the load shrank as well. Groups start 1.00 us apart in the mean, four in 4.0 us instead of 4.26, so that the term went 2 us beyond its end of -75. Its reason, DVE as the limit and no need of the faster clock, is right (396.3 us at 0.53). *C*: the forecast said that the number of switches stays, and it does: the step behind the marks goes, and one between 3 and 128 rows comes. The padding still took 14 us, just inside the 15 allowed, because the step that goes cost 0.14 us a group and the one that comes 0.10 (with the matmul after it). *D* is hidden, as said (its own sum, 790 for 807, would have been -17, not -5; 0 was measured).

*F and G* together gave 74 of 92 (the parts named in G add up to 37 us, not 39). Layer four's groups are 2.5 us at the low and 1.7 at the high clock, as costed (2.5 and 1.75), and the clock is high for half of the time, where the forecast took a third. What it mis-sized is the load: the group with it takes 3.6 us in the mean, where the forecast had 3.05 at the low clock and 3.85 at the high, 3.3 in its mix.

*H* was right in its sum (131 for 120) and in each duration, but not in what the reader would take from it. The forecast priced the new operations and took the old stage's length as it stood. The run with four plain reductions shows that the pair maximum is worth 3 us of the 131, so that the number came out right for a reason that the forecast didn't give. What both versions lack is the comparison in DVE's queue, which the marks replace. DVE in layer four's maximum of the kernel before:

```profile
7876.36 0.35 DVE L1625 TENSOR_SCALAR gat_max_hot<-gat_max_wide,g_iota_part 125x512 bf16<-125x512 bf16 x1
7876.62 0.69 DVE L1830 TENSOR_REDUCE gat_max_group_top<-gat_max_ps_m 125x1 f32<-125x512 f32 x1
```

The reduction starts 0.26 us after it, 98 us over 376 groups. That this is the greater part of the 131 is read from the trace; it was not tried alone.

*I* was right to 19 us with a group of 2.62 instead of 2.55. The forecast named the chain over the exponential as its dear end (2.95) but took TensorE as the limit. The chain was half exposed: every second group took 2.8 to 3.0, those between 2.4, and the reordering gave 93 us.

Rival 2's rule, that only busy time counts, doesn't fit the run with 66 rows: in layer two's maximum TensorE is busier than with 128 (334.43 us of 381 against 256.95 of 375), and its clock is lower (0.53 against 0.91). The Trainium skill, "TensorE: Matmul & The Clock Gate", "Part 1: The HAM clock gate", makes the clock a matter of how busy TensorE is; by this case's rows that isn't all. With 128 rows the matmuls of 512 columns stand 0.22 us apart with their weight loads beside them, so that the cost which the same page's "Part 3: Packing small matmuls" would have put on these loads is shown by no run here.

## What to carry to other kernels

Where matmuls of few rows alternate with full ones, look at the distance of their starts and at the granted clock of the stretch, and fill the small operand up with rows that add zero. Half measures brought little here: 32 rows took 3 us off the 9830 of 8 rows and 64 rows 20, but all 128 rows 1388. Before a clever reduction is credited, count the elements that the limiting engine reads: two passes over 1024 are no fewer than four over 512. When a stage has become fast, the next loss is in the order of the queues: an exponential behind a later group's one-hot cost 93 us, and sixteen numbers loaded in front of one group, in place of four in front of each, another 116.

## What was not expected of the hardware

- The loss at a change of height is the same for 8, 32 and 64 rows beside 128, 0.19 us at 1.2 GHz (in layer two's sum 0.09 to 0.14 at 2.4), and there is none for 66 beside 128. From 3 rows it comes with 64 and 128 (0.31 us from start to start for 0.22), but not with 8 and 32.
- The clock can fall with the height alone: 66 for 128 rows lowers it from 0.91 to 0.53 in a stage whose time doesn't change (396.3 and 395.2 us), but not in layer four's maximum (1.00 with both). Zeros or ones in the padded rows made no difference (0.93 with both).
- A register load in TensorE's stream took 0.31 us for one number, mostly 0.33 for four, and 1.10 to 1.37 for sixteen.
